# Filling a row table by groups, and four changes of order in a fused attention and expert kernel

## The edit

Five places. The filling is issued in 64 parts (for each group's share of rows, eight regions) with a semaphore for each share, and a group's scatter waits for its share alone. The table of late blocks is computed in two halves with block 14 between them, from two sums prepared earlier; POOL's order in the last routing is adapted. In the drain the values of the second attention (TensorE), their division (VectorE) and the next exponential (ScalarE) go ahead of the block of that tile. In steps with both attentions the first half of the gate's output product goes ahead of the last tile's two gate products on TensorE. In step 0 POOL normalises ahead of the first gate, and VectorE reads the next scores ahead of each gate.

```diff
-        filled = sem("filled")
+        filled = [sem(f"filled{g}") for g in range(groups)]
@@ sync
-                filled, 16)
-            for e in range(EXPERTS):
-                sp.dma_start(sorted_in[e * room:(e + 1) * room, :].rearrange("(n p) d -> p n d", p=P),
-                             filling[:].to_broadcast([P, room // P, ROW])).then_inc(filled, 16)
+                filled[-1], 16)
+            for g in range(groups):
+                for e in range(EXPERTS):
+                    rows = GT if g + 1 < groups else room - g * GT
+                    at = e * room + g * GT
+                    sp.dma_start(sorted_in[at:at + rows, :].rearrange("(n p) d -> p n d", p=P),
+                                 filling[:].to_broadcast([P, rows // P, ROW])).then_inc(filled[g], 16)
@@ gpsimd, drain
+                pool.wait_ge(filled[s.g - 2], 16 * EXPERTS)
                 for p in range(TILES):
                     scatter(s, p)
                     one_block(2 + p)
@@ gpsimd, last_route
                 rest(13)
+                rest(14)
                 pool.wait_ge(positions_ready, groups)
                 pool.wait_ge(rest_sum, groups)
+                pool.wait_ge(filled[groups - 1], 16 * (EXPERTS + 1))
                 for t in range(TILES):
                     scatter(s, t)
+                rest(15)
+                store(12)
+                store(13)
+                for b in range(16, early):
+                    rest(b)
                 for b in range(14, early):
-                    store(b - 2)
-                    rest(b)
-                for b in range(early - 2, early):
                     store(b)
@@ gpsimd, body
                     if s.attn1:
+                        if p == 0 and not s.attn2:
+                            normalise(s, 0)
                         gated(s, p)
-                        if p == 0:
+                        if p == 0 and s.attn2:
                             normalise(s, 0)
...
-                            pool.wait_ge(filled, 16 * (1 + EXPERTS))
+                            pool.wait_ge(filled[s.g - 2], 16 * EXPERTS)
                         scatter(s, p)
@@ scalar, drain
                     copy_out("2", turned2(s, p), s, p)
-                    one_block(4 + p)
                     if p + 1 < TILES:
                         exp2(s, p + 1)
+                    one_block(4 + p)
@@ vector, first_blocks
+                step(nc.vector.tensor_tensor(skip_by[:], taken[:, 1:], taken[:, 0:EXPERTS], ALU.subtract))
+                step(nc.vector.tensor_scalar(late_starts[:], starts[:], taken[:, 0:1], None, ALU.add))
@@ vector, rows_up_to: skip_by and late_starts stand for three steps with skipped
-            def last_blocks():
+            def last_ends():
...
-                rows_up_to(padded_end[:], padded[:], range(early, blocks), taken)
@@ vector, drain
                         scores2_in(s, p + 1)
+                    out2(s, p)
                     one_block(4 + p)
-                    out2(s, p)
@@ vector, last_route
                 one_block(13)
-                last_blocks()
-                for b in range(14, early):
+                last_ends()
+                one_block(14)
+                rows_up_to(padded_end[:], padded[:], range(early, blocks), taken)
+                for b in range(15, early):
                     one_block(b)
@@ vector, body: without attn2, gate_times(s, p) goes behind scores1_in(s, p + 1)
@@ tensor, drain
                         scores2(s, p + 1)
+                    values2(s, p)
                     one_block(4 + p)
-                    values2(s, p)
@@ tensor, body
+                    if s.attn2 and p == TILES - 1:
+                        pe.wait_ge(score1_free, s.item1(TILES))
+                        pe.wait_ge(gated_ready, s.item1(2))
+                        w_part(s, range(0, 2))
                     for name, at in ((f"fg{p}", FF), (f"fh{p}", 0)):
                         done(s, name, mm_x(claim(s, name), wff1_hi, wff1_lo, at + p * P))
...
-                    if s.attn2 and p == TILES - 1:
-                        pe.wait_ge(score1_free, s.item1(TILES))
-                        pe.wait_ge(gated_ready, s.item1(2))
-                        w_part(s, range(0, 2))
```

## The computation

```python
xn, cn = layer_norm(layernorm(x)), layer_norm(context)
sim  = q(xn) @ k(cn)                      # 16 heads of 64, one shared k and v
out  = softmax(sim) @ v @ Wo
ff   = xn @ Wff1                          # h and gate, 512 each
x    = x + out + (silu(gate) * h) @ Wff2
z    = layernorm(x)
z    = z + attention(layer_norm(z)) @ wo  # 16 heads of 8
h2   = layer_norm(z)
idx  = argmax(h2 @ gate_w + gate_b)       # one of 8 experts for each token
x    = x + z + relu(h2 @ w1[idx] + b1[idx]) @ w2[idx] + b2[idx]
```

## The kernel as it stood

| | |
|---|---|
| time, median of 3 | 641.09 us (640.66 to 642.2) |
| profiled execution: time, span | 642.01 us, 640.2 us |
| busy: PE, DVE, ACT, POOL | 556.1, 449.0, 376.3, 312.0 us |
| steady step, stretch 220 to 281 us: PE busy, granted clock | 58.22 us of 61, 1.00 |
| stretch 159 to 220 us: PE busy, granted clock | 51.14 us of 61, 0.86 |
| bytes moved, stretch 98 to 159 us | 270 GB/s |
| bytes moved, stretch 220 to 281 us | 11 GB/s |
| chain that ended last: PE, DVE, SyncE's queue, DMA | 32%, 27%, 20%, 7% |

### One profiled run, no edit

How to read it: one execution, slowest core, us unless ns; L and a number is a source line. 1 busy time by engine, 2 the same in 40 slices (tenths; PEclk the granted TensorE clock), 3 DMA queues, 4 the chain that set the end, 5 groups by cost and what they waited for, 6 DMA issues and landing times.

```text
span 640.2 us, 18091 instructions
## 1 busy us (share of the span) xinstructions
PE 556.1 (87%) x7401; PEld 432.2 (68%) x7401; DVE 449.0 (70%) x1157; ACT 376.3 (59%) x623; POOL 312.0 (49%) x312
## 2 busy tenths in 40 slices
PE   2788888995599999999999999999999977886994
PEld 1556676764377676776676667766776766786994
DVE  5565399567555697679758966894599576786773
ACT  3465467555255577558746774676567266563771
POOL 6333543352154555256535635553445375275774
PEclk9989999999779999999999999999999999997998
DMA  9599999999800000000000000001300102123230
GB/s 220 131 286 272 279 281 276 274 261 265 239 24 10 2 10 18 9 3 19 18 1 3 18 18 1 6 24 29 130 10 19 44 22 80 40 63 96 81 101 16
DMA packets 54225, 59.20 MB, mean 92 GB/s; under 512 B 5743, under 2 KB 49780, under 8 KB 54144
## 3 DMA queue, kind: packets, MB, share of 16 engines
q1 hardware_dynamic: 51360, 51.74, 31.3%
q0 software_dynamic: 2784, 6.32, 2.8%
HBM read 16.86 MB, written 41.64 MB: 91 GB/s over the span
## 4 chain that ended last, share of the span: by engine, by line
PE 32%; DVE 27%; SPq 20%; DMA 7%; issue 5%; POOL 4%; ACT 4%; POOLq 0%; ACTq 0%; DVEq 0%
PE score L1275 15%; SPq L458 15%; PE shared L1275 13%; DMA sorted_in<-filling 7%; DVE max L946 4%; DVE prob L947 4%; DVE max L951 4%; POOL out_x L583 3%; PE shared L1323 3%; DVE stage L988 2%; DVE sum L958 2%; DVE stage L952 2%; DVE prob_even L952 2%; PE shared L1271 1%; DVE tanh_g L996 1%
## 5 line engine op out<-in xcount | busy, mean ns | idle before, releaser
L696 ACT COPY pT<-shared 128x512 f32<-128x512 f32 x128 | 69.4, 593 | 32.9 <-PE shared L1323 32.7
L494 POOL TENSOR_TENSOR rstd_rows<-var_rows,minus_half 128x8 f32<-128x8 f32 (+1 forms) x16 | 21.5, 1344 | 105.5 <-DVE var_rows L919 52.9
L549 POOL TENSOR_TENSOR ffT<-ffT,tanh_g 128x512 f32<-128x512 f32 x32 | 40.8, 1277 | 53.0 <-DVE tanh_g L996 51.1
L1275 PE MATMUL score<-oT,wo_s 64*128 64x256 f32 x512 | 59.3, 382 | 2.1 <-ACT oT L702 2.1
L583 POOL DMA_INDIRECT out_x<-qT,token_i x39 | 38.9, 997 | 37.3 <-DVE qT L1117 26.1
L542 POOL TENSOR_TENSOR stage<-stage,inv 128x1024 f32<-128x1024 f32 x16 | 30.4, 1898 | 54.6 <-DVE inv L959 54.6
L1275 PEld LDWEIGHTS score<-oT,wo_s 64*128 64x128 f32 x512 | 51.4, 187 | 6.7 <-issue 3.5
L702 ACT COPY oT<-shared 128x512 f32<-128x512 f32 x64 | 34.4, 589 | 32.1 <-PE shared L1275 32.1
L1275 PE MATMUL score<-k1T,qT 64*64 64x64 f32 x2048 | 40.7, 228 | 10.1 <-issue 9.0
L988 DVE RECIPROCAL stage<-shared 128x128 f32<-128x128 f32 x32 | 30.4, 949 | 27.1 <-PE shared L1275 27.1
L761 ACT COPY qT<-shared 128x512 f32<-128x512 f32 x64 | 37.6, 587 | 19.8 <-PE shared L1275 15.6
(11 more groups left out here) (212 smaller groups left out, 1477.9 us busy)
## 6 DMA issues: line engine op xcount, KB each, us to landing
sorted_in<-filling SPq DMA_DIRECT2D x8, 4240.5 KB, 41.9
qT<-sorted_in SPq DMA_DIRECT2D x39, 128.5 KB
expert_all<-in_experts SPq DMA_DIRECT2D x2, 2312.0 KB, 19.4
wo_s<-in_wo SPq DMA_DIRECT2D x2, 512.0 KB, 9.1
out_x<-qT,token_i POOLq DMA_INDIRECT x39, 2.4
x_s<-in_x SPq DMA_DIRECT2D x2, 256.0 KB, 4.1
expert_all<-in_ctx SPq DMA_DIRECT2D x2, 256.0 KB, 4.6
stage<-in_wq SPq DMA_DIRECT2D x1, 512.0 KB, 3.8
```

What stands on the lines that cost most here:

```text
L549: nc.gpsimd.tensor_tensor(ffT[:, p, :], ffT[:, p, :], tanh_g[:], ALU.mult).then_inc(gated_ready, 1)
L696: free(s, name, nc.scalar.copy(to[:, half * HP // 2:(half + 1) * HP // 2, :], take(s, name)[:].rearrange("p (h t) -> p h t", h=HP // 2)))
L1275: return nc.tensor.matmul(to, lhsT, rhs, start=start, stop=stop)
```

## A guess before measuring

The prediction took TensorE work to bound the kernel nearly everywhere, with one large hole in step 2. It summed 641.1 - 18.1 (hole) - 2 (drain) - 3.5 (output product) = 617.5 us, range 611.5 to 624.

## Measured

Change in run time: -4.1%.

The changed kernel takes 613.13 us (median of 4, 612.4 to 618.73); the kernel before took 641.64 us beside it. The ratio is 0.9591, 95% interval 0.9554 to 0.9628. The profiled execution has a span of 612.0 us where it was 640.2.

What follows compares the result with a forecast made beforehand.

Steps and rivals of the forecast that it cites:

- The hole, 18.1 us: Step 2's first scatter on POOL waits for the whole row-table filling; 72.1 us against a steady 54.0, all 18.1 counted.
- The output product ahead of the last gate, 0.5 us a step: On TensorE, fills part of PE's 2.8 idle us in each of seven steps; estimated 0.5 us each, 3.5 us.
- Step 0's order, counted as nothing: The changed order of work in step 0; the prediction counted it as nothing in its sum.
- Step 1, counted as nothing: The prediction does not single out step 1; its sum has no separate term for it.
- Values ahead of blocks in the drain, 2 us: In the drain, a tile's division waits behind a block on VectorE; values ahead save 0.5 us on four tiles, 2 us.
- The way to the other side: Step 2's scatters land late, costing 12 us; the product delays seven last gates by some 2 us: about 649 us; slower 0.02.

## Afterwards

### Why the prediction came out right, and where its terms were off

The forecast was 617.5 us with a range of 611.5 to 624, and the kernel took 613.1. The main cause is the one it named: the first scatter on POOL waited for the filling of the whole row table, and everything behind it in POOL's program waited along. The hole that it made was worth 19.0 of the 28.2 us between the first traces of the two kernels. With the same transfers as the changed kernel but one wait for all of them, the kernel took 641.8 us (one run), its first scatter waited 35.9 us and step 2 took 92.5 us instead of 59.6. With the fills in parts, each group's scatter waits for its share alone, and the wait is gone: in the kernel before with this change alone step 2 took 60.9 us. With the large fills and their one wait put back alone, the changed kernel took 626.3 us instead of 616.2 and step 2 76.2 us.

That the time came out 4.4 us from the forecast is in part luck. Two things that the sum counted as nothing nearly cancelled each other: step 0 became 2.4 us shorter and step 1 3.7 us longer.

**The hole, 18.1 us.** The forecast subtracted a steady step's length from that of the disturbed step 2. Measured: step 2 became 20.3 us shorter, of which 1.3 belong to the moved product; the hole was worth 19.0. The method was sound to 1 us, and took in the lower clock: the granted clock of 159 to 220 us went from 0.86 to 1.00 (1.00 is the upper of its two levels, 2.4 GHz), with TensorE busy 59.4 of these 61 us instead of 51.1. Inside that hole TensorE also stood still for 1.7 and 4.9 us for another reason (see step 1 below), but the second of these ended at 159.3 us, 14 us before the scatter went on.

**The output product ahead of the last gate, 0.5 us a step.** This is the term that was mis-sized: it is 1.3 us, 7.9 us measured over six steps and about 9 in seven, instead of 3.5. The estimate was a guess at a part of TensorE's 2.8 idle us in a steady step. The trace of the kernel before had the number. On TensorE's timeline of that kernel, at the last tile:

```profile
433.46 0.50 PE L1275 MATMUL shared<-xnT_hi,wff_hi 128*128 128x512 f32 x1 [1.26 <-DVE stage L989]
...
434.26 1.89 PE L1275 MATMUL score<-ffT,wff_s 128*128 128x256 f32 x8
```

The second gate product waits 1.26 us for VectorE, and the output product, which has 1.9 us of work and needs nothing from that division, stands just behind it. The same wait stands once in each of the five steady steps, 1.25 or 1.26 us long. Moved ahead, the product fills it whole. With it alone put back, steps 2 to 7 were 1.3 us longer each and the kernel took 621.8 us, against 616.2 (the kernel before took 629.9 and 630.2 us beside them).

**Step 0's order, counted as nothing.** The milestone of step 1 comes 2.4 us earlier in the changed kernel. In the kernel before with only the fills in parts it stayed where it was (67.9 us), and in the changed kernel with the large fills put back it came at 65.3 us, so the order of step 0 gives this, not the filling.

**Step 1, counted as nothing.** It took 66.3 us instead of 62.6, in spite of the moved product. TensorE stood still there for 1.5 and 4.5 us, in the middle of runs of small matmuls, for nothing that the chain names. The chain of the changed kernel (start us, duration us, what; "issue" is time in which an engine waited for nothing that the profile shows):

```profile
81.60 1.54 issue
...
88.30 0.25 PE score L1291 x3
88.56 4.47 issue
93.03 1.98 PE score L1291 x61
```

All eight traces have such standstills in step 1, 22 together, ahead of the same three matmuls. They came to 2.6 and 3.6 us (the kernel before, two traces), 2.3 (the changed kernel with the large fills put back), 6.0 and 4.8 (the changed kernel, two traces), 4.4 (the kernel before with only the fills in parts), 4.9 (the changed kernel with the product put back) and 2.7 (the parts with one wait for all). What TensorE waited for shows in the trace's DMA packets, one by one. The page of the changed kernel lists a queue for instructions (packets, MB, share of the 16 DMA engines' time):

```profile
q8 instruction: 59, 0.97, 0.7%
```

Each of the 22 standstills ended 1.3 to 1.6 us after a packet of this queue had landed; for the longest the packet landed at 91.5 us, and TensorE went on at 93.0. In steps 3 to 7, where no fills run, all eight traces together have one such standstill of over 0.3 us, of 0.4. So TensorE waited for its instructions, which came late while the fills kept the DMA engines busy. The agreement in time shows this; no run moved those packets.

Whether the small parts make them later than the large fills is open. With the same transfers and the same TensorE program, the packet of the longest standstill landed 26.3 us after the opening of step 1 in the changed kernel's first trace, and 21.8 us with one wait for all the parts. In the first pair of traces the standstills were 3.4 us longer, and behind the long one the granted clock fell: the 61 matmuls after it took 1.98 us where the kernel before took 1.15. By an estimate from the clock's rows (0.50 from 93 to 96 us, 0.79 from 96 to 99) that cost 2.1 us more. Together this is about the 5.0 us that step 1 lost, the 3.7 and the 1.3 of the moved product.

**Values ahead of blocks in the drain, 2 us.** The forecast said that a tile's division waits behind a block on VectorE. The two rows it named give only the length of a tile's step, but VectorE's timeline bears it out: before, the division at 545.5 us stands behind the block's last step at 545.3; after, it stands at 511.5 ahead of the block at 512.7. The step from tile to tile became shorter, 5.8 instead of 6.8 us, but the stretch from the drain's start to its output projection won only 1.3 us in the first pair of traces and lost 0.3 in the second. From the drain's start to the end, the five traces with the new order and the table in halves took 124.1 to 125.9 us, 125.0 in the mean, and the three without them 125.9 to 127.6, 126.7 in the mean: 1.7 us for both changes and the end together, with a spread as large. No run put either back alone, so the worth of each stays open.

**The way to the other side.** The forecast's strongest way to a slower kernel assumed that step 2's scatters, meeting the filling, would land late and hold the step for 12 us. They do land late: 8.1 us from issue to landing in the median of the four (6.9 to 9.6) instead of 2.6, and VectorE waits once, 3.5 us, for one of them; yet step 2 takes 59.56 us, no longer than the steps after it. Nor did the product, placed ahead, delay the last gate by 2 us: the steps became shorter by 1.3. The Trainium skill ("DMA: Bandwidth & Descriptors", Queues, rings and completion order) says that each DMA engine takes the queues in turn, a packet from each. The trace agrees as far as it goes: scatters behind a saturated queue landed some 5.5 us later, and were not kept until the filling had ended.

**What the result depends on.** The gain is not a constant. In a later set of runs the changed kernel took 616.2 us and the kernel before 630.2, so 14 us instead of 28. The two traces of the kernel before differ in one place: the last fill landed at 172.4 us in the first and at 163.1 in the second, and the hole was 19.0 or 6.0 us long. In the shorter one TensorE also waited 4.6 us for instructions, beside POOL's wait; what each cost there is not separated, and why the filling ended earlier is not shown. The changed kernel, which no longer waits for that moment, took 612.4 to 618.7 us in the first set and 613.9 to 618.9 in the later one.

### What to carry to other kernels

A bulk transfer that runs beside the work still has a first reader; give that reader a wait for its own share. Size such a hole by a steady step's length against the disturbed one's, and expect its size to move with the moment at which the transfer ends (6.0 or 19.0 us here), so that what is gained ahead of the hole can be lost in it. For a change of order, look in the timeline for the wait just ahead of the moved work: here the work was longer than the wait (1.9 against 1.26 us) and needed nothing that was waited for, and the whole wait was the gain. Where TensorE stands still for nothing that the chain names, look at when the packets of the instruction queue land.

### What the runs showed of the hardware

With eight fills of 4,240 KB each, 278, 291 and 294 GB/s moved in the stretch from 37 to 98 us (three traces); with the same bytes in 64 parts of 514 or 643 KB it was 236 to 252 GB/s (five traces), 15% less in the mean. With the parts and one wait for all of them the last part landed near 183 us; the large fills ended at 172.4 and 163.1. Size and order changed together, so the size alone is not shown to be the reason. The Trainium skill ("DMA: Bandwidth & Descriptors", Bandwidth) advises transfers of 1 MiB and more, by figures for loads; for these fills, which are stores, the runs agree in direction.

While such fills ran, TensorE stood still 22 times in step 1 of the eight traces, 0.4 to 4.5 us long, and each time went on 1.3 to 1.6 us after a packet of the instruction queue had landed.

The granted clock does not fall with every such gap. In the changed kernel's first trace it was 0.50 of full speed, its lower level (1.2 GHz), from 93 to 96 us, behind the 4.5 us standstill; in its second trace it was 0.50 from 99 to 102 us, behind one of 2.2 us; with the product put back it was 0.59 from 93 to 96 us, behind one of 3.1 us. In the other five traces, whose standstills in step 1 were 0.4 to 1.7 us long, it stayed at 1.00 from 78 to 138 us.
